# Row gathers without an index bound: a zero row for the pads instead of skipped indices

## The edit

The tables get one more row, which is set to zeros early on; the index of a pad is lowered to N, that row, by a minimum on VectorE; both kinds of indirect DMA are issued without a bound. (The collections' indices were already limited to their zero row.)

```diff
-    t0 = nc.dram_tensor("h0_rows", [N, F], f32, kind="Internal").ap()
-    t1 = nc.dram_tensor("h_rows", [N, ROW], f32, kind="Internal").ap()
+    t0 = nc.dram_tensor("h0_rows", [N + 1, F], f32, kind="Internal").ap()
+    t1 = nc.dram_tensor("h_rows", [N + 1, ROW], f32, kind="Internal").ap()
...
-        zrow = sb("zrow", [1, F])
+        zrow = sb("zrow", [1, ROW])
...
-        t0_v = t0.rearrange("(t p) f -> p t f", p=P)
-        t1_v = t1.rearrange("(t p) c -> p t c", p=P)
+        t0_v = t0[0:N, :].rearrange("(t p) f -> p t f", p=P)
+        t1_v = t1[0:N, :].rearrange("(t p) c -> p t c", p=P)
...
             sp.dma_start(a2[:, :], a).then_inc(w_in, 16)
+            sp.wait_ge(consts, 1)
+            sp.dma_start(t0[N:N + 1, :], zrow[:, 0:F]).then_inc(pad_rows_in, 16)
+            sp.dma_start(t1[N:N + 1, :], zrow[:, :]).then_inc(pad_rows_in, 16)
...
             gp.wait_ge(t0_in, 16)
+            gp.wait_ge(pad_rows_in, 32)
...
                         bass.IndirectOffsetOnAxis(ap=idx[g][:, c * CH + e:c * CH + e + 1], axis=0),
-                        bounds_check=N - 1, oob_is_err=False).then_inc(gath[slot(n)], 16)
+                        bounds_check=None).then_inc(gath[slot(n)], 16)
...
                         bass.IndirectOffsetOnAxis(ap=eidx[g][:, t:t + 1], axis=0),
-                        bounds_check=P * CAP[g], oob_is_err=False).then_inc(ends[l][tile // 4], 16)
+                        bounds_check=None).then_inc(ends[l][tile // 4], 16)
...
                 done(v.tensor_tensor(idx[g][:, :], idx[g][:, :], pad[:, 0:cap], ALU.add))
+                done(v.tensor_scalar(idx[g][:, :], idx[g][:, :], N, None, ALU.min))
                 v.sem_inc(queue_ready, 1)
```

More of the change, by code:

```diff
@@ L205, in build @@
         stored = [sem(f"stored{s}") for s in range(RSLOTS)]
-        zrow_in = sem("zrow_in")
+        zrow_in = sem("zrow_in"); pad_rows_in = sem("pad_rows_in")
         ends = [[sem(f"ends{l}_{b}") for b in range(8)] for l in range(2)]
@@ L292, in _ @@
             for g in range(GROUPS):
-                sp.dma_start(run[g][P * CAP[g]:P * CAP[g] + 1, :], zrow[:, :]).then_inc(zrow_in, 16)
+                sp.dma_start(run[g][P * CAP[g]:P * CAP[g] + 1, :], zrow[:, 0:F]).then_inc(zrow_in, 16)
             for n in range(BEHIND, L0CH):
```

## The program it belongs to

```python
h = jnp.maximum(_layernorm(x), 0.0)
x = x + L0(h, adj)          # per row: elementwise max of h over its neighbours, 0 without any
h = jnp.maximum(_layernorm(x), 0.0)
x = x + L1(h, W, a, adj)    # graph attention
...
def L1(input, W, a, adj):
    h = input @ W
    e = leaky_relu((h @ a_src)[:, None] + (h @ a_dst)[None, :], 0.2)
    valid = (adj > 0) & (h.sum(axis=1) != 0)[None, :]
    att = where(valid, softmax(where(valid, e, -1e9), axis=1), 0.0)
    L = valid.sum(axis=1)
    top = att.max(axis=1)
    attention = where(att >= THR, att, 0.0) * L[:, None]
    attention = where((top > THR)[:, None], attention, 0.0)
    return elu(h + attention @ h)
```

## Baseline

| what | value |
|---|---|
| time, median of 3 runs | 743.84 us (743.44 to 743.89) |
| the profiled execution's span | 741.0 us |
| the profiled execution: GpSimd busy | 510.9 us (69%) |
| VectorE busy | 495.6 us (67%) |
| ScalarE busy | 250.4 us (34%) |
| TensorE busy | 180.8 us (24%) |
| gathers, collections | 396, 63 |
| GpSimd's idle time ahead of gathers put down to issue | 118.8 us over 390 gathers |

### Profiler output for the unedited kernel

How to read it: one execution, slowest core, us unless ns; L and a number is a source line. 1 busy time by engine, 2 the same in 40 slices (tenths; PEclk the granted TensorE clock), 3 DMA queues, 4 the chain that set the end, 5 groups by cost and what they waited for, 6 DMA issues and landing times.

```text
span 741.0 us, 6905 instructions
## 1 busy us (share of the span) xinstructions
PE 180.8 (24%) x1430; PEld 150.0 (20%) x1430; DVE 495.6 (67%) x1695; ACT 250.4 (34%) x403; POOL 510.9 (69%) x479
## 2 busy tenths in 40 slices
PE   0424568760555500000003574025000000000000
PEld 0324455540444400000003464025000000000000
DVE  8889988999999998802336634874802881750684
ACT  2668856760246400000002341101000790450373
POOL 7300277777777777777777628887777777777774
PEclk9967586675555555555556577557555555555555
DMA  8969959994199823323212461112100461351254
GB/s 322 364 230 411 390 197 415 408 409 180 41 332 417 318 72 130 144 85 107 78 40 75 101 186 44 26 28 56 34 9 15 136 204 46 83 185 33 72 197 115
DMA packets 40728, 124.78 MB, mean 168 GB/s; under 512 B 10587, under 2 KB 23838, under 8 KB 36460
## 3 DMA queue, kind: packets, MB, share of 16 engines
q1 hardware_dynamic: 20438, 96.31, 33.3%
q0 software_dynamic: 14688, 20.64, 11.5%
q10 hardware_dynamic: 5564, 7.44, 2.7%
HBM read 101.73 MB, written 32.28 MB: 181 GB/s over the span
## 4 chain that ended last, share of the span: by engine, by line
DVE 36%; POOL 36%; issue 15%; ACT 4%; DMA 3%; PE 2%; POOLq 1%; ACTq 1%; DVEq 1%
POOL gathered L375 31%; DVE K L814 9%; DVE running L770 8%; POOL arena L389 5%; DVE ps L978 3%; DVE diag L724 2%; DVE Q L923 1%; ACT running L446 1%; PE ps L574 1%; DVE L_rest L801 1%; ACT arena L536 1%; DVE L_rest L925 1%; DVE K L803 1%; DVE qv L843 1%; DVE st L737 1%
## 5 line engine op out<-in xcount | busy, mean ns | idle before, releaser
L375 POOL DMA_INDIRECT gathered<-h_rows,idx x396 | 418.3, 1056 | 190.5 <-issue 118.8
L574 PE MATMUL ps<-diag,arena 128*128 128x128 f16 x1024 | 106.6, 289 | 114.2 <-DVE K L814 53.9
L574 PEld LDWEIGHTS ps<-diag,arena 128*128 128x128 f16 x1024 | 92.7, 134 | 132.2 <-DVE K L814 74.9
L814 DVE MAX8 K<-ps 128x8 f32<-128x256 f32 x248 | 101.4, 424 | 9.1 <-PE ps L574 6.9
L770 DVE SCALAR_TENSOR_TENSOR running<-running,cont,gathered 128x128 f32<-128x128 f32 x217 | 75.8, 349 | 46.5 <-DMA gathered<-h_rows,idx 40.7
L422 ACT ACTIVATE arena<-arena 128x4096 f16<-128x4096 int32 x22 | 79.5, 3612 | 71.6 <-DVEq L828 50.4
L389 POOL DMA_INDIRECT arena<-running,eidx x63 | 68.1, 1080 | 19.2 <-issue 19.2
L536 ACT ACTIVATE arena<-gathered,arena 128x128 f32<-128x128 f32 x176 | 66.4, 400 | 19.3 <-DVEq L1204 15.8
L770 DVE SCALAR_TENSOR_TENSOR running<-running,cont,arena 128x128 f32<-128x128 f32 x173 | 61.0, 353 | 10.4 <-ACT arena L536 4.9
L493 ACT ACTIVATE sd<-mv,epsb 128x4 f32<-128x4 f32 x8 | 2.4, 297 | 159.3 <-DVEq L1085 159.3
L1171 DVE COPY qv<-gathered 128x8 f32<-128x8 f32 (+1 forms) x23 | 3.8, 187 | 76.2 <-DMA gathered<-h_rows,idx 75.9
(11 more groups left out here) (217 smaller groups left out, 449.9 us busy)
## 6 DMA issues: line engine op xcount, KB each, us to landing
arena<-in_adj_t SPq DMA_DIRECT2D x32, 2048.0 KB, 11.4
running<-running SPq DMA_DIRECT2D x38, 512.0 KB, 2.7
gathered<-h_rows,idx POOLq DMA_INDIRECT x396, 2.6
running<-running ACTq DMA_DIRECT2D x10, 512.0 KB, 7.8
h_rows<-arena SPq DMA_DIRECT2D x8, 260.0 KB, 3.3
h_rows<-running ACTq DMA_DIRECT2D x1, 2048.0 KB, 7.7
arena<-in_adj SPq DMA_DIRECT2D x1, 2048.0 KB, 9.9
out<-arena SPq DMA_DIRECT2D x8, 256.0 KB, 2.2
```

The lines of the kernel that those rows point to most:

```text
L375: gp.indirect_dma_start(G[:, slot(n) * CH + e, 0:wide], None, src, bass.IndirectOffsetOnAxis(ap=idx[g][:, c * CH + e:c * CH + e + 1], axis=0),
L574: last = nc.tensor.matmul(ps[0][:, bank, at:at + P], mask[s][:, col:col + P], diag[:, c, :], start=c < 2, stop=c >= 2)
L814: ins = v.max(K[:, t % 2, s * M8:(s + 1) * M8], ps[0][:, s // 2, s % 2 * 2 * P:(s % 2 + 1) * 2 * P])
```

## Forecast, written ahead of the run

The prediction took GpSimd's issue of gathers to bound the kernel from 86 us on. Removing the bound would save 428 x 0.06 = 26 us, with nothing lost to the fetched pads, giving 718 us, range 680 to 748.

## Measured

The edit saved 2.4% of the run time.

| what | before | after |
|---|---|---|
| time, median | 743.64 us (742.98 to 743.89) | 725.6 us (723.12 to 728.96) |
| ratio to before, 95% interval | | 0.9761 (0.9734 to 0.9787) |
| the profiled execution's span | 741.0 us | 722.9 us |
| GpSimd busy | 510.9 us | 480.0 us |
| instructions in all | 6905 | 6451 |

A forecast was written before the change was run, and what follows sets the result against it.

The forecast's parts named there:

- GpSimd's issue bounds the kernel from 86 us on: From 86 us to layer 0's last collection, gathers 1.30 us apart leave no other gap; VectorE waits 9.91 us per chunk of eight.
- The size of one issue's saving, estimated at 0.06 us: At each issue, dropping the bound saves a fifth of the 0.30 us gap, 0.06 us; no row priced it.
- the skipping of pads: At the gathers: a skipped index saves GpSimd no time, late gathers take the same 1.00 us, so fetching pads costs none.
- 428 issues on the path, after which VectorE sets the end: Layer 0's 220 gathers and 32 collections, layer 1's 176 gathers up to 687 us; then VectorE's weights and sums.
- Spread over these stretches the pads are nothing beside an 11.5% busy queue: On the gather queue: some 18,500 more rows, 9.6 MB, fetched at no noticeable cost.
- The way to a slower end, one row that yields too little: At each list's end: one address yields under 50 GB/s, chunks land late, VectorE waits, to about 765 us; slower had 0.18.
- The forecast of 718 us, 26 us saved: Whole kernel: 428 x 0.06 = 26 us saved, giving 718 us, range 680 to 748; faster had 0.57.

## Afterwards

### Why the prediction was right, and where it wasn't

**The outcome's main cause.** An indirect DMA that carries a bound on its indices takes GpSimd 997 ns, one without 945 ns (medians), and GpSimd's row of issues sets the time over most of the kernel. With the bound put back on the changed kernel, and nothing else, the time was 743.65 us, that of before. The issues' busy time fell by 24.3 us at the gathers and 6.7 us at the collections, 31.0 us in all. Of these, 459 times 52 ns are 23.9 us; the rest comes from issues that last far longer than the median (five gathers of 4 to 6 us, the collections at the end) and became shorter too. 11.8 us were given back to a new wait (12.09 us, in place of 0.30 us of issue), and 1.1 us net to the waits ahead of gathers (17.48 us instead of 16.10 ahead of layer 1). That leaves the 18.1 us between the spans.

**GpSimd's issue bounds the kernel from 86 us on: right before the change.** The savings of the issues appear in the end of the span nearly one for one wherever nothing new waits. In layer 1 the first gather starts 1.8 us earlier than before and the last collections begin 13.2 us earlier.

**The size of one issue's saving, estimated at 0.06 us: right in size, wrong in place.** The forecast took a fifth of the 0.30 us between two gathers, as their preparation, without a row that priced it; that the size came out right was luck. The gap stayed at 0.30 us, and the gather itself became shorter by 52 ns. The kernel before does move the bound into a register ahead of every issue, 459 times; with the bound put into a register once, the instructions fell from 6905 to 6449, the gather stayed at 1000 ns, and the time was 741.51 us. The register moves were hidden; the bound itself was not. Nor was it the skipping of pads, as the forecast had held: with the bound put back and no pad skipped a gather took 997 ns.

**428 issues on the path, after which VectorE sets the end: too few.** Before, the 31 collections at the end follow on from the gathers at 688.29 us without a gap, and the last of them starts at 730.22 us, so they too were on the path. Six of them took 1.4 to 1.5 us there, while VectorE worked on the output; after, beside the same operations of VectorE, the last one starts at 712.65 us and those around it take 0.94 to 1.03 us. With the bound put back six took 1.45 to 1.51 us again, so there the difference was up to 0.5 us an issue; why, the traces don't tell. This end gave 4.9 of the 18.1 us (from 13.2 us gained where the last collections begin to 18.1 at the end).

**"Spread over these stretches the pads are nothing beside an 11.5% busy queue": this step failed.** The bytes were forecast well (9.6 MB; measured 30.29 - 20.64 = 9.65), their price was not. The queue's share of the 16 DMA engines rose from 11.5% of 741.0 us to 31.2% of 722.9, or from 1,363 to 3,609 us summed over the 16 engines; for some 18,700 more rows that is 0.12 us a row, where the rows of before cost 1,363 us for about 40,000, or 0.034 us. Nor were they spread: the pads stand at the end of each group's lists, so that from about 150 to 210 us the gathers are nearly all pads (before, their queue moved 0.01 to 0.09 MB in 10 us there, and about 0.5 MB with all pads fetched from 128 rows), while the adjacency is still being loaded. Between 140 and 260 us the DMA engines are 99% busy or more; before it was 88% up to 180 us and 68% after. With 128 zero rows instead of one, and the same bytes, the share was 15.2%, 0.02 us for each row more (1,731 - 1,363 = 368 us), and the time 713.46 us.

**The way to a slower end, one row that yields too little: the right mechanism at another place and a smaller price.** It was expected where VectorE waits for the late gathers at each list's end, for 20 us net. It came through the loads of the adjacency (26.7 us to land instead of 10.5 between 180 and 300 us), a search that ended 21 us later, a store that took 28.6 us to land, and GpSimd's wait of 12.09 us for that store ahead of layer 0's first collection. All that GpSimd had gained up to there, 11.0 us, was lost at that one wait. With the bound put back and the same one zero row, loads and search were as late, but the store landed in 3.1 us, 25 us before GpSimd came at its slower pace, and nothing was lost.

The Trainium skill states on its page DMA: Bandwidth & Descriptors (section "Issuing engines are not separate DMA queues") that transfers started from ScalarE, SyncE or GpSimd run on the same 16 DMA engines and interleave there. The traces agree: GpSimd's fetches of one row held up loads that SyncE had issued, from 11.4 to 14.9 us at the median.

The forecast of 718 us, 26 us saved, came near to 725.6 in part by luck: the busy time of the issues fell by 31.0 us, more than forecast because the last collections had been left out, and the waits grew by 12.9 us that had not been foreseen. With 128 zero rows, where the wait ahead of the collection is gone, the change is worth 30 us, 4.1%, and not 18.

### What to carry to other kernels

Where GpSimd's issue of indirect DMAs is the path, make the indices legal before the DMA and leave the bound off; here that was worth 52 ns for each of 459 issues. Don't let all pads fetch one row: give each partition a row of its own; here that took one column of constants and made the kernel 12 us faster. When an engine gets faster, look at what it had been too late to wait for: here a store that was done by 270 us, 46 us before GpSimd came for it, turned into the next wait, because the same change also made the search that feeds it late and its transfer slow.

### What the runs showed of the hardware

- A bound on an indirect DMA of 128 rows costs GpSimd 52 ns at the median, whether its value is moved into a register each time or once, and whether rows are skipped or not (997, 1000 and 997 ns with it, 945 and 944 without). Beside VectorE's operations on the output, at the end, a collection with a bound took up to 1.51 us, one without at most 1.03 and 1.23 us in the two kernels; in layer 0 collections of 1.4 us occur with and without a bound.
- 459 register moves between these DMAs cost no time that the traces show: the gap stayed at 0.30 us with them and without them.
- Reading one row of 512 bytes over and over took the DMA engines about 0.12 us a row on average over the kernel, reading 128 rows side by side 0.02 us. It is no fixed price: between 285 and 290 us the same 0.24 MB on the gather queue took 88.2% of the engines in one kernel and 21.3% in the one with the bound back. Without a bound the median landing of a gather was 6.6 us with one zero row and 2.5 us with 128. Why one row is slow (the memory, or the way to it) the runs don't tell.
